# Norms of the last three stages: the variance as rows, the power on 128 columns, the rows spread by DMA

## The chip, the cores and the metric

One core of one Trainium2 chip. The metric is the device time of one execution in microseconds, less being better. All times here are of the kernel as a whole.

## The reference

Four stages run one after the other on 4096 tokens of 128 channels. Each one adds its result to its input and normalises the sum over the channels (no scale or offset):

```python
x = _layernorm(x + _L0_attn_ref(x, ...))
x = _layernorm(x + _L0_ffn_ref(x, ...))
x = _layernorm(x + _L1_attn_ref(x, ...))
x = _layernorm(x + _L1_ffn_ref(x, ...))

def _layernorm(x, axis=-1, eps=1e-05):
    m = jnp.mean(x, axis=axis, keepdims=True)
    v = jnp.var(x, axis=axis, keepdims=True)
    return (x - m) / jnp.sqrt(v + eps)
```

Stage 0 is a decaying linear attention with a gate. Stage 1 is a mixture of 32 experts (8 per token) with a shared one. Stage 2 is a causal linear attention with 16 heads of 64. Stage 3 is a mixture of 16 experts (4 per token) with a shared one.

## The kernel before, in words

The activations lie transposed in `XT`, with the 128 channels on partitions and the 4096 tokens along rows. They are worked through in 8 groups of 512 tokens, stage by stage. A group's main work is a list of units. Its tail (the residual sum, the norm, and the routing for the next expert stage) runs as steps that are hooked between the units of the next group. `schedule` walks the same lists for every engine, and `TAIL` and `TAIL2_AT` say at which unit a step stands. For stages 1 and 3 `TAIL` holds pairs of a name and the number of units since the step before it (`placed` adds them up). For stage 2 `TAIL2_AT` names the unit directly. An engine runs its queue in order, so the place of a step in its list decides what waits behind it.

Stages 1 and 3 handle two experts at a time as a pair (16 and 8 pairs, and one for the shared expert). A pair has four units: gate, up, weight, down. Full fp32 precision is reached by splitting both operands into a high and a low part and adding three products (`product`, L674 to L678): high times high, high times rest, rest times high. For the hidden layer ACT makes `h_hi` (L1041) and GpSimd the rest `h_lo` (L1590), and the down product, three pairs later, waits for `h_lo` (L762). ACT also makes the Silu (L1121), and VectorE multiplies it in (L1350, L1325). TensorE's matmul at L809 spreads the routing weights by a selector.

Stage 2 handles chunks of 128 tokens: features q and kv, transposed keys (kT, L847), scores (sc, L861) that VectorE masks (L1391), numerator (num, L874 and L883), denominator (den, L890 and L895), state update (U, L902). The denominators go to DRAM and back over all partitions by DMAs on SyncE (L638, L644), and VectorE multiplies by them at L1363. After the norm of stage 2 come the router's logits (L1000), the scores (L1210) and nine routing parts on VectorE. All of these are hooked into the next group too.

The norm's tail, in stages 1 to 3, has these steps. All weights that write the residual are centred beforehand, so the sum `r` has mean zero and only its variance is needed.

- `r`: VectorE adds `XT` and bank 6 (L1557). `sq`: ACT squares it (L1204).
- `var`: four matmuls (`variance`, L935), whose weights are 128 tokens' columns of `sq` and whose moving operand is one column of 1/128. The result is 128 x 4 in bank `T`, tokens on partitions.
- `ve`: VectorE adds eps (L1561). `pow`: GpSimd raises it to -1/2 on 128 x 4 (L1687).
- `bc`: four matmuls (`spread`, L941) against the identity turn this into rows, the same on all partitions, in `T`.
- `xo`: VectorE multiplies `r` by `T` into `XT` (L1564). In stage 3 SyncE then stores the group (L666).

Each fp32 matmul appears in the profile as two records of TensorE (PE) and two weight loads (PEld).

Of the kernel before, what the change touches and what calls it, by code (L numbers as in the profile page):

```python
# [25 lines left out]
ALU = mybir.AluOpType  # L26
# [3 lines left out]
P = 128  # L30
# [3 lines left out]
GROUP = 512  # L34
NG = TOK // GROUP
CH = 128
# [150 lines left out]
def loop2():  # L187
# [24 lines left out]
TAIL2_AT = (  # L212
    ("y0", ("num", 0, 1)), ("y1", ("num", 0, 2)), ("wo0", ("U", 0, 0)), ("wo1", ("U", 0, 1)), ("wo2", ("kv", 2, 1)),
    ("wo3", ("kv", 2, 3)), ("r", ("kT", 2, 0)), ("sq", ("kT", 2, 1)), ("var", ("num", 1, 1)), ("ve", ("num", 1, 1)),
    ("pow", ("num", 1, 1)), ("bc", ("num", 1, 3)), ("xo", ("num", 1, 3)),
    ("logit", ("kv", 3, 0)), ("sig", ("kv", 3, 1)), (0, ("kT", 3, 0)), (1, ("num", 2, 0)), (2, ("num", 2, 1)),
    (3, ("num", 2, 2)), (4, ("num", 2, 3)), (5, ("den", 2, 0)), (6, ("U", 2, 0)), (7, ("U", 2, 1)),
    (8, ("num", 3, 1)), ("cwT", ("num", 3, 3)), ("cw", ("den", 3, 0)),
)
# [30 lines left out]
def emptied(kind, g, unit):  # L250
# [8 lines left out]
    if step == "sc":  # L259
# [11 lines left out]
TAIL = (  # L271
    (),
    (("h1", 2), ("d0", 6), ("h2", 0), ("d1", 1), ("d2", 2), ("r", 3), ("sq", 1),
     ("var", 2), ("ve", 0), ("pow", 1.5), ("bc", 6), ("xo", 0)),
    tuple((name, LOOP2.index(u)) for name, u in TAIL2_AT),
    (("h1", 0), ("d0", 2), ("h2", 2), ("d1", 1.5), ("d2", 2.5), ("r", 2), ("sq", 3),
     ("var", 3.5), ("ve", 0.5), ("pow", 0), ("bc", 6), ("xo", 0)),
)
SLOTS = (tuple(slice(k, min(k + 5, NPAIR[0] + 1)) for k in range(0, NPAIR[0] + 1, 5)),
         tuple(slice(k, min(k + 3, NPAIR[1] + 1)) for k in range(0, NPAIR[1] + 1, 3)))  # L280
# [1 line left out]
DRAIN = ("h1", "d0", "h2", "d1", "d2")  # L282

ROUTE_OPS = ((2, 3, 3, 1, 1, 1, 3, 3, 4), (4, 3, 3, 3, 2, 1, 3, 3, 4))


def following(stage, g):
# [87 lines left out]
def build(nc, a, out):  # L375
    with ExitStack() as ctx:
        def sb(name, shape, dt=F32):
            return ctx.enter_context(nc.sbuf_tensor(name, shape, dt))
# [98 lines left out]
        ogb = sq  # L477
        w_mean = sb("w_mean", [P, NPAIR[0] + 1])
        var = sb("var", [P, NC])
        rstd = sb("rstd", [P, NC])  # L480
        minus_half = sb("minus_half", [P, NC])
        sg = [sb(f"sg{i}", [P, NC, RG, 8]) for i in range(2)]
# [74 lines left out]
        c_kT, c_mask = sem("c_kT_ready"), sem("c_masked_ready")  # L557
        c_num, c_yn, c_add = sem("c_numerator_ready"), sem("c_numerator_read"), sem("c_state_added")
        d_den = [sem(f"c_denominator_rows_stored{b}") for b in range(2)]
        d_rb = [sem(f"c_denominator_rows_spread{b}") for b in range(2)]  # L560
        c_den = sem("c_denominator_step")
        c_empty = {"er": c_er, "v": c_v, "kT": c_kT, "mask": c_mask, "den": c_den, "add": c_add}
# [42 lines left out]
        @block.sync  # L605
        def _(sp):
            sp.dma_start(XT[:, 0:GROUP], a["x"][:, 0:GROUP]).then_inc(d_x0, 16)
            sp.dma_start(w0[:, 0:4, :], a["aW"]).then_inc(d_w0, 16)
            sp.dma_start(cst[:, C_LAMQ:C_END], a["cst"][:, C_LAMQ:C_END]).then_inc(d_cst, 16)
            sp.dma_start(wg1_T, a["aWg1"].rearrange("e d -> d e"), allow_slow_non_contiguous=True).then_inc(d_wg, 16)  # L610
            sp.dma_start(wg2, a["aWg2"]).then_inc(d_wg, 16)
            sp.dma_start(cst[:, C_MASK0:C_LAMQ], a["cst"][:, C_MASK0:C_LAMQ]).then_inc(d_mask, 16)
            sp.dma_start(XT[:, GROUP:TOK], a["x"][:, GROUP:TOK]).then_inc(d_x, 16)
            sp.dma_start(gb[:, :], a["gb"]).then_inc(d_tail, 16)
            sp.dma_start(w_route[0][:, :], a["gw1"]).then_inc(d_tail, 16)
            sp.dma_start(rbias[0][:, :], a["gb1"]).then_inc(d_tail, 16)
            sp.dma_start(sel_stage, a["sel"]).then_inc(d_sel, 16)
            sp.dma_start(w_f[0], a["w0"]).then_inc(d_w13[0], 16)
            sp.wait_ge(init_pool, 1)
            sp.wait_ge(sel_ready, 2)  # L620
            sp.dma_start(w2[:, :, :], a["w2"]).then_inc(d_w2, 16)

            w2o_q = w2o[:, :, :].rearrange("p (q h) e -> p q h e", h=2)
            from_q = a["w2o"].rearrange("p (q i) e -> p q i e", i=2)
            for h in range(2):
                for i in range(2):
                    sp.dma_start(w2o_q[64 * i:64 * i + 64, :, h, :],
                                 from_q[64 * h:64 * h + 64, :, i, :]).then_inc(d_w2, 16)
            sp.dma_start(w_route[1][:, :], a["gw3"]).then_inc(d_w2, 16)
            sp.dma_start(rbias[1][:, :].rearrange("p (g k) -> p g k", g=RG)[:, :, 0:4],  # L630
                         a["gb3"].rearrange("p (g k) -> p g k", g=RG)).then_inc(d_w2, 16)

            def spread_denominators(g, c):

                n, turn = g * NC + c, g * 2 + c // 2
                wait_apart(sp, c_den, 2 * n + 2, passed_sp)
                wait(sp, d_rb[c % 2], 32 * turn)
                sp.dma_start(den_rows[c % 2].rearrange("q r h t -> (q r h) t"), rden[:, c % 2, :])\  # L638
                  .then_inc(d_den[c % 2], 16)
                wait_apart(sp, d_den[c % 2], 16 * (turn + 1), passed_sp)  # L640
                wait(sp, c_yT, 2 * (n - 1))
                for i in range(2):
                    src = den_rows[c % 2, :, i:i + 1, :, :].rearrange("q i h t -> i q h t")
                    sp.dma_start(rb[64 * i:64 * i + 64, c % 2, :, :, :], src.to_broadcast([64, 4, 2, CH]))\  # L644
                      .then_inc(d_rb[c % 2], 16)

            def main(stage, g, par, hook):
                if stage == 2 and isinstance(g, int) and g == 0:
                    sp.wait_ge(f_d[0], NG * (NPAIR[0] + 1))
                    sp.dma_start(w_f[1], a["w1"]).then_inc(d_w13[1], 16)  # L650
                if stage == 2:
                    for u, (step, c, _) in enumerate(LISTS2[list_of(g)]):
                        hook(u)
                        if step == "den":
                            spread_denominators(g, c)
                elif stage == 0:
                    for u in range(len(list0(g))):
                        hook(u)
                else:
                    for u in range(len(UNITS[stage])):  # L660
                        hook(u)

            def tail(stage, g, par, k):
                if k == "xo" and stage == 3:
                    sp.wait_ge(*stored(3, g))
                    sp.dma_start(out[:, cols(g)], XT[:, cols(g)]).then_inc(d_out, 16)  # L666

            schedule(sp, main, tail)
            sp.wait_ge(d_out, 16 * NG)


        @block.tensor
        def _(pe):
# [271 lines left out]
            def tail(stage, g, par, k):  # L945
# [37 lines left out]
                elif k == "var":  # L983
                    if stage:
                        wait(pe, t_xo, n)
                        wait(pe, t_cw, {1: NG, 2: g + NG, 3: 2 * NG}[stage])
                    else:
                        pe.wait_ge(t_r, n + 1)
                    pe.wait_ge(t_sq, n + 1)
                    variance(t_var)  # L990
                elif k == "bc":
                    pe.wait_ge(t_rs, n + 1)
                    spread(t_bc)
                elif k == "logit":
                    pe.wait_ge(t_xo, n + 1)
                    if stage == 0:
                        wait(pe, t_cw, g)
                    for c in range(NC):
                        at = bass.ds(g * GROUP + c * CH, CH)
                        last = pe.matmul(logits_in(stage, g)[:, c * EXPERTS[i]:(c + 1) * EXPERTS[i]], XT[:, at],  # L1000
                                         w_route[i][:, :], start=True, stop=True)
                    last.then_inc(t_logit, 1)
                elif k == "cwT":
                    if stage == 0 and g == 0:
                        pe.wait_ge(ident_ready, 1)
                    if stage == 0 and g == NG - 2:
                        pe.wait_ge(t_xo, NG)
                    pe.wait_ge(t_cwp, rn + 1)
                    for c in range(NC):
                        last = pe.transpose(weights_in(stage, g)[0:96, c * CH:(c + 1) * CH], parts[:, c, :, :], ident16[:, :])  # L1010
                    last.then_inc(t_cwt, 1)
# [210 lines left out]
        def _(dve):  # L1222
# [313 lines left out]
            def tail(stage, g, par, k):  # L1536
# [21 lines left out]
                                             in1=bank[6][:, :], op0=ALU.mult, op1=ALU.add).then_inc(t_r, 1)  # L1558
                elif k == "ve":
                    dve.wait_ge(t_var, n + 1)  # L1560
                    dve.tensor_scalar(var[:, :], T[:, 0:NC], 1e-5, None, ALU.add).then_inc(t_ve, 1)  # L1561
                elif k == "xo":
                    dve.wait_ge(t_bc, n + 1)
                    dve.tensor_tensor(XT[:, cols(g)], r[:, :], T[:, :], ALU.mult).then_inc(t_xo, 1)  # L1564
                elif isinstance(k, int):
                    route(i, rn, k)

# [8 lines left out]
        def _(pool):  # L1576
# [101 lines left out]
            def tail(stage, g, par, k):  # L1678
# [5 lines left out]
                    pool.tensor_tensor(rstd[:, :], var[:, :], minus_half[:, :], ALU.pow).then_inc(a_rs, 1)  # L1684
                elif k == "pow":
                    wait_apart(pool, t_ve, n + 1, passed_pool)
                    pool.tensor_tensor(rstd[:, :], var[:, :], minus_half[:, :], ALU.pow).then_inc(t_rs, 1)  # L1687

            pool.memset(rbias[1][:, :], PAD).then_inc(init_pool, 1)
            pool.memset(minus_half[:, :], -0.5).then_inc(init_half, 1)  # L1690
# [79 lines left out]
```

## Time and profile before

| what | value |
|---|---|
| median of 3 runs | 1434.13 us (1426.01 to 1434.76) |
| the profiled execution | 1428.41 us |
| its span, first to last instruction | 1426.6 us |
| its mean granted TensorE clock | 0.973 of full speed |
| busy in the span | PE 1321.9 us (93%), PEld 948.8 (67%), DVE 869.0 (61%), ACT 629.0 (44%), POOL 374.0 (26%) |

PE is TensorE's matmuls, PEld its weight loads, DVE VectorE, ACT ScalarE, POOL GpSimd, SP SyncE. Stage 1 lies at about 305 to 640 us of the span, stage 2 at about 640 to 1215 us, stage 3 behind it. The durations of the rows come from this one execution. "idle before, releaser" in brackets is how long the engine stood idle ahead of the instruction, and what ended that.

### The profile page before, as it was taken

The page shows a single profiled execution, that of the slowest core. Times are in us where ns is not written, and L with a number is a line of the kernel's source. Part 1 is how long each engine was busy: PE and PEld are TensorE (multiplying, and loading weights), DVE is VectorE, ACT ScalarE, POOL GpSimd, SP SyncE. Part 2 cuts the span into 40 slices and gives each one's busy share as a digit, 9 for nine tenths or more (in the row PEclk, how much of TensorE's full clock was granted, in tenths as well). Part 3 has the DMA queues.
Part 4 walks back from the last instruction along what each step waited for, and adds up shares of the span by engine and source line. Part 5 has one row for each costly group of instructions (what it writes and reads, how often), then busy time and mean ns, then how long its engine had stood idle before and what let it go on. Part 6 is the DMA issues. An engine that isn't in the chain of part 4 may idle for free.

```text
span 1426.6 us, 28334 instructions
## 1 busy us (share of the span) xinstructions
PE 1321.9 (93%) x11314; PEld 948.8 (67%) x11314; DVE 869.0 (61%) x2082; ACT 629.0 (44%) x1140; POOL 374.0 (26%) x341
## 2 busy tenths in 40 slices
PE   6999888889999999989999999999999996799997
PEld 4666555567777777757767666666767674477775
DVE  4578778587655555545547475747575754755553
ACT  4433333354454444565535354444444431444443
POOL 1111111135656555540000000000000000256564
PEclk9999998799999999999999999999999997999999
DMA  6110000000000000010111010111111111000000
GB/s 236 43 20 2 1 2 1 1 1 1 1 1 0 1 0 1 1 50 18 42 30 44 25 50 23 47 26 44 30 40 30 39 35 34 1 8 16 8 16 15
DMA packets 27802, 35.05 MB, mean 25 GB/s; under 512 B 4016, under 2 KB 25528, under 8 KB 26936
## 3 DMA queue, kind: packets, MB, share of 16 engines
q1 hardware_dynamic: 27672, 33.25, 8.2%
q8 instruction: 90, 1.47, 0.4%
q14 instruction: 40, 0.33, 0.1%
HBM read 29.05 MB, written 4.19 MB: 23 GB/s over the span
## 4 chain that ended last, share of the span: by engine, by line
PE 74%; DVE 12%; issue 6%; ACT 4%; POOL 3%; DMA 1%; DVEq 0%; POOLq 0%; SPq 0%; ACTq 0%
PE bank L676 13%; PE bank L678 11%; PE bank L677 11%; PE bank L883 5%; PE bank L861 4%; PE bank L979 4%; PE bank L725 4%; PE bank L874 3%; PE bank L809 3%; PE bank L941 3%; PE bank L902 2%; PE bank L935 2%; PE bank L895 2%; PE bank L847 2%; DVE probs L1263 1%
## 5 line engine op out<-in xcount | busy, mean ns | idle before, releaser
L1350 DVE TENSOR_TENSOR ft<-fs,bank 128x512 f32<-128x512 f32 x192 | 132.0, 687 | 186.7 <-PE bank L678 185.0
L1121 ACT ACTIVATE fs<-bank 128x512 f32<-128x512 f32 x208 | 124.5, 598 | 272.3 <-PE bank L678 272.3
L1590 POOL TENSOR_TENSOR h_lo<-y_or_h,h_hi 128x512 fp32r<-128x512 f32 x144 | 185.6, 1291 | 215.9 <-ACT h_hi L1041 215.4
L676 PE MATMUL bank<-x_hi_r,w_hi 128*128 128x512 f32 x480 | 206.5, 430 | 14.5 <-DVE arena L1363 9.7
L678 PE MATMUL bank<-x_hi_r,w_lo 128*128 128x512 f32 x480 | 192.3, 401 | 0.0
L677 PE MATMUL bank<-x_lo,w_hi 128*128 128x512 f32 x480 | 191.6, 399 | 0.0
L1144 ACT ACTIVATE fs<-bank 128x512 f32<-128x512 f32 x128 | 77.1, 603 | 168.8 <-PE bank L678 168.8
L1391 DVE TENSOR_TENSOR probs<-bank,cst 128x512 f32<-128x512 f32 x128 | 82.1, 684 | 71.0 <-PE bank L861 70.7
L1263 DVE TENSOR_TENSOR probs<-bank,cst 128x512 f32<-128x512 f32 x128 | 85.0, 686 | 63.9 <-PE bank L725 62.6
L676 PEld LDWEIGHTS bank<-x_hi_r,w_hi 128*128 128x128 f32 x480 | 92.1, 192 | 43.9 <-issue 13.2
L676 PE MATMUL bank<-h_hi,w_hi 128*128 128x512 f32 x208 | 114.0, 548 | 4.6 <-POOL h_lo L1590 4.4
L1584 POOL TENSOR_TENSOR x_lo<-XT,x_hi_r 128x512 fp32r<-128x512 f32 x24 | 30.9, 1288 | 327.6 <-ACT x_hi_r L1031 327.6
L678 PEld LDWEIGHTS bank<-x_hi_r,w_lo 128*128 128x128 f32 x480 | 92.0, 192 | 21.9
L677 PEld LDWEIGHTS bank<-x_lo,w_hi 128*128 128x128 f32 x480 | 92.2, 192 | 18.7 <-issue 1.2
L1590 POOL TENSOR_TENSOR h_lo<-arena,h_hi 128x512 fp32r<-128x512 f32 x64 | 82.8, 1294 | 76.5 <-ACT h_hi L1041 76.5
L1041 ACT ACTIVATE h_hi<-y_or_h 128x512 fp32r<-128x512 f32 x144 | 88.8, 623 | 18.0 <-DVE y_or_h L1325 16.9
L1687 POOL TENSOR_TENSOR rstd<-var,minus_half 128x4 f32<-128x4 f32 x32 | 34.9, 1091 | 230.3 <-DVE var L1561 230.3
L725 PE MATMUL bank<-arena 64*128 64x256 f32 x512 | 76.5, 420 | 17.1 <-DVE arena L1242 11.4
L1325 DVE TENSOR_TENSOR y_or_h<-ft,bank 128x512 f32<-128x512 f32 x136 | 91.8, 679 | 0.1
L809 PE MATMUL bank<-CW,sel 96*128 96x512 bf16 x192 | 76.3, 397 | 15.8 <-DVE y_or_h L1325 15.7
L1135 ACT ACTIVATE arena<-bank 128x512 f32<-128x512 f32 x64 | 34.7, 594 | 117.1 <-PE bank L883 117.1
L883 PE MATMUL bank<-probs,v 128*64 128x128 f32 x1024 | 85.1, 288 | 0.0
(198 smaller groups left out, 2637.1 us busy)
## 6 DMA issues: line engine op xcount, KB each, us to landing
arena<-den_rows SPq DMA_DIRECT2D x64, 256.0 KB, 5.5
w_ffn<-in_w SPq DMA_DIRECT2D x1, 3264.0 KB, 20.2
den_rows<-rden SPq DMA_DIRECT2D x32, 64.0 KB, 1.5
out<-XT SPq DMA_DIRECT2D x8, 256.0 KB, 2.1
XT<-in_x SPq DMA_DIRECT2D x1, 1792.0 KB, 9.1
w_ffn<-in_w SPq DMA_DIRECT2D x1, 1728.0 KB, 7.1
w<-in_w SPq DMA_DIRECT2D x1, 1536.0 KB, 6.7
w<-in_sel SPq DMA_DIRECT2D x1, 1152.0 KB, 13.3
```

What stands on the lines that cost most here:

```text
L676: pe.matmul(out_, w, x, start=start, stop=False)
L677: pe.matmul(out_, w, x_rest, start=False, stop=False)
L678: return pe.matmul(out_, w_rest, x, start=False, stop=stop)
L725: last = pe.matmul(bank[RING0[(j + h) % len(RING0)]][:, t * CH:(t + 2) * CH], k0[mine % 2][rows, t0], qbd[mine % 2][rows, c % NC, 4 * (m % ...
L809: pe.matmul(bank[4 + s % 2][:, :], sel[i][:, s, :], CW[:, cols(g)], start=True, stop=True).then_inc(f_w[i], 1)
L883: last = pe.matmul(bank[4 + h][64 * i:64 * i + 64, o_], v2[:, c % 2, head, 0:D2], probs[:, c % 2, head, :], start=False, stop=True)
L1041: act.activation(h_hi[:, s % 3, :], fh[s % 3], ACT.Copy).then_inc(f_hh[i], 1)
L1121: act.activation(fs[:, s % 2, :], bank[s % 2][:, :], ACT.Silu).then_inc(f_s[i], 1)
L1263: dve.tensor_tensor(probs[:, n % 2, 4 * m:4 * m + 4, :], bank[RING0[j % len(RING0)]][:, :].rearrange("p (h t) -> p h t", h=4), mask0[:, 4 ...
L1325: dve.tensor_tensor(fh[s % 3], ft[:, s % 2, :], bank[4 + s % 2][:, :], ALU.mult).then_inc(f_h[i], 1)
L1350: dve.tensor_tensor(dst, fs[:, s % 2, :], bank[2 + s % 2][:, :], ALU.mult).then_inc(f_t[i], 1)
L1590: pool.tensor_tensor(h_lo[:, s % 3, :], fh[s % 3], h_hi[:, s % 3, :].bitcast(F32), ALU.subtract).then_inc(f_hl[i], 1)
```

## The change

In stage 1, stage 2 and stage 3, except for the very last group of stage 3, the norm works with tokens along rows:

- `var`: four matmuls with 32 equal columns of 1/128 as weights and 128 tokens of `sq` as the moving operand. Chunk c writes partitions 32c to 32c+31, so the result is 128 x 128 in `T`, each row of a quarter the same.
- `ve` and `pow` run on 128 x 128 instead of 128 x 4.
- `bc` is gone. SyncE issues four DMAs in its place, each from one partition (0, 32, 64, 96) of the power's result to all 128 partitions of a new tile `rstd_wide`, 64 KB written by each.
- `xo` waits for the DMAs and takes its second input from `rstd_wide` in SBUF, not from PSUM.
- The places: in stage 1 `xo` moves from unit 24 to unit 32, in stage 3 from 23 to 30. In stage 2 it moves from ("num", 1, 3) to ("kv", 3, 1), and the logits, the scores and the first routing part one to three units back.

```diff
-    ("pow", ("num", 1, 1)), ("bc", ("num", 1, 3)), ("xo", ("num", 1, 3)),
-    ("logit", ("kv", 3, 0)), ("sig", ("kv", 3, 1)), (0, ("kT", 3, 0)), (1, ("num", 2, 0)), (2, ("num", 2, 1)),
+    ("pow", ("num", 1, 1)), ("xo", ("kv", 3, 1)),
+    ("logit", ("kv", 3, 3)), ("sig", ("kT", 3, 0)), (0, ("kT", 3, 1)), (1, ("num", 2, 0)), (2, ("num", 2, 1)),
...
-     ("var", 2), ("ve", 0), ("pow", 1.5), ("bc", 6), ("xo", 0)),
+     ("var", 2), ("ve", 0), ("pow", 1.5), ("xo", 14)),
...
-     ("var", 3.5), ("ve", 0.5), ("pow", 0), ("bc", 6), ("xo", 0)),
+     ("var", 3.5), ("ve", 0.5), ("pow", 0), ("bc", 0), ("xo", 13)),
...
+def rows_by_dma(stage, g):
+
+    return stage > 0 and not (stage == 3 and g == NG - 1)
...
+        var_rows, rstd_rows, rstd_wide = sb("var_rows", [P, CH]), sb("rstd_rows", [P, CH]), sb("rstd_wide", [P, GROUP])
...
+                n = tails(stage, g)
+                if k == "pow" and rows_by_dma(stage, g):
+                    sp.wait_ge(t_rs, n + 1)
+                    sp.wait_ge(t_xo, n)
+                    for c in range(NC):
+                        sp.dma_start(rstd_wide[:, c * CH:(c + 1) * CH],
+                                     rstd_rows[32 * c:32 * c + 1, None, :].to_broadcast([1, P, CH])).then_inc(d_rows, 16)
...
-                    variance(t_var)
-                elif k == "bc":
+                    if rows_by_dma(stage, g):
+                        for c in range(NC):
+                            last = pe.matmul(T[32 * c:32 * c + 32, 0:CH], mean_w[:, 0:32], sq[:, c * CH:(c + 1) * CH],
+                                             start=True, stop=True)
+                        last.then_inc(t_var, 1)
+                    else:
+                        variance(t_var)
+                elif k == "bc" and not rows_by_dma(stage, g):
...
-                    dve.tensor_scalar(var[:, :], T[:, 0:NC], 1e-5, None, ALU.add).then_inc(t_ve, 1)
+                    if rows_by_dma(stage, g):
+                        dve.tensor_scalar(var_rows[:, :], T[:, 0:CH], 1e-5, None, ALU.add).then_inc(t_ve, 1)
...
-                    dve.wait_ge(t_bc, n + 1)
-                    dve.tensor_tensor(XT[:, cols(g)], r[:, :], T[:, :], ALU.mult).then_inc(t_xo, 1)
+                    if rows_by_dma(stage, g):
+                        dve.wait_ge(d_rows, 64 * (n - NG + 1))
+                        spread_rstd = rstd_wide
+                    else:
+                        dve.wait_ge(t_bc, NG + 1 if stage else g + 1)
+                        spread_rstd = T
+                    dve.tensor_tensor(XT[:, cols(g)], r[:, :], spread_rstd[:, :], ALU.mult).then_inc(t_xo, 1)
...
-                    pool.tensor_tensor(rstd[:, :], var[:, :], minus_half[:, :], ALU.pow).then_inc(t_rs, 1)
+                    if rows_by_dma(stage, g):
+                        wait(pool, d_rows, 64 * (n - NG))
+                        pool.tensor_tensor(rstd_rows[:, :], var_rows[:, :], minus_half[:, 0:1].to_broadcast([P, CH]),
+                                           ALU.pow).then_inc(t_rs, 1)
+                    else:
+                        pool.tensor_tensor(rstd[:, :], var[:, :], minus_half[:, :], ALU.pow).then_inc(t_rs, 1)
```

## Rows read from the trace of the kernel before

**Rows 1.** The page, part 4: shares of the chain that ended last.

```profile
PE 74%; DVE 12%; issue 6%; ACT 4%; POOL 3%; DMA 1%; DVEq 0%; POOLq 0%; SPq 0%; ACTq 0%
```

**Rows 2.** Busy time by stretch, stage 1 and stage 2: PE, PEld, DVE, ACT, POOL, clock, DMA share.

```profile
335.00:640.00 305.00, 298.18 (x1331) 222.82 (x1329) 169.68 (x276) 152.84 (x275) 175.25 (x144) 0.99 0.02 7
...
660.00:1215.00 555.00, 530.13 (x6612) 377.25 (x6606) 329.40 (x844) 236.79 (x449) 18.56 (x14) 0.98 0.14 36
```

**Rows 3.** The chain of waits, stage 1: start us, us, what.

```profile
345.45 0.78 PE bank L935 x8
346.24 0.34 PE bank L676
...
349.13 0.24 PE bank L678
...
350.30 0.89 PE bank L941 x8
```

**Rows 4.** TensorE weight loads in order of time, stage 3: start us, us.

```profile
1356.55 0.10 PEld L809 LDWEIGHTS bank<-CW,sel 96*128 96x128 bf16 x1 [0.28 <-issue]
1357.24 0.97 PEld L941 LDWEIGHTS bank<-cst,rstd 128*128 128x128 f32 x8 [0.59 <-POOL rstd L1687]
1358.13 0.19 PEld L676 LDWEIGHTS bank<-h_hi,w_hi 128*128 128x128 f32 x1
...
1360.33 0.20 PEld L676 LDWEIGHTS bank<-h_hi,w_hi 128*128 128x128 f32 x1
```

**Rows 5.** The chain of waits, stage 2: start us, us, what.

```profile
736.71 0.98 PE bank L935 x8
...
741.60 1.09 PE bank L941 x8
```

**Rows 6.** Instructions in order of time: a column-tiled run, and entry to one.

```profile
149.83 1.76 PE L746 MATMUL bank<-probs,v 128*32 128x128 f32 x32
...
748.30 0.55 PEld L902 LDWEIGHTS bank<-v,cst 128*64 128x64 f32 x16 [0.35 <-issue]
```

**Rows 7.** Groups of GpSimd instructions by line, whole span.

```profile
L1687 POOL TENSOR_TENSOR rstd<-var,minus_half 128x4 f32<-128x4 f32 x32 | 34.9, 1091 | 230.3 <-DVE var L1561 230.3
...
L1617 POOL TENSOR_TENSOR arena<-arena,cst 128x256 f32<-128x256 f32 x16 | 11.6, 726 | 45.6 <-DVE arena L1242 45.6
L1608 POOL TENSOR_TENSOR arena<-arena,cst 128x512 f32<-128x512 f32 x8 | 10.2, 1274 | 44.2 <-DVE arena L1242 44.2
```

**Rows 8.** Instructions in order of time, stage 1, group 0.

```profile
347.93 1.02 POOL L1687 TENSOR_TENSOR rstd<-var,minus_half 128x4 f32<-128x4 f32 x1
...
349.89 1.28 POOL L1590 TENSOR_TENSOR h_lo<-y_or_h,h_hi 128x512 fp32r<-128x512 f32 x1 [0.95 <-ACT h_hi L1041]
...
351.65 0.68 DVE L1564 TENSOR_TENSOR XT<-r,bank 128x512 f32<-128x512 f32 x1
...
352.47 0.58 PE L676 MATMUL bank<-h_hi,w_hi 128*128 128x512 f32 x1
```

**Rows 9.** Instructions in order of time, stage 3, the group of the weight loads above.

```profile
1356.55 0.62 ACT L1041 ACTIVATE h_hi<-y_or_h 128x512 fp32r<-128x512 f32 x1
...
1358.43 0.69 DVE L1564 TENSOR_TENSOR XT<-r,bank 128x512 f32<-128x512 f32 x1 [0.94 <-PE bank L941]
```

**Rows 10.** DMA issues of the page, and one line of SyncE (ns min/median/max).

```profile
arena<-den_rows SPq DMA_DIRECT2D x64, 256.0 KB, 5.5
...
den_rows<-rden SPq DMA_DIRECT2D x32, 64.0 KB, 1.5
...
L638 SPq DMA_DIRECT2D den_rows<-rden x32: 319/325/339, 662.8 to 1194.1; - x32
```

**Rows 11.** One line of VectorE, both inputs in SBUF: duration ns min/median/max.

```profile
L1550 DVE TENSOR_TENSOR arena<-sq,gate x8: 691/1386/1389, 56.9 to 287.9; 128x512 f32<-128x512 f32 x8
```

**Rows 12.** Instructions in order of time, stage 2.

```profile
738.17 1.39 POOL L1687 TENSOR_TENSOR rstd<-var,minus_half 128x4 f32<-128x4 f32 x1 [23.17 <-DVE var L1561]
...
751.04 0.69 DVE L1385 SCALAR_TENSOR_TENSOR cst<-ft,fs 128x512 f32<-128x512 f32 x1 [0.47 <-ACT ft L1145]
```

More of the change, by code:

```diff
@@ L559, in build @@
         d_den = [sem(f"c_denominator_rows_stored{b}") for b in range(2)]
+        d_rows = sem("rstd_rows_spread")
         d_rb = [sem(f"c_denominator_rows_spread{b}") for b in range(2)]
@@ L1560, in tail @@
                     dve.wait_ge(t_var, n + 1)
-                    dve.tensor_scalar(var[:, :], T[:, 0:NC], 1e-5, None, ALU.add).then_inc(t_ve, 1)
+                    if rows_by_dma(stage, g):
+                        dve.tensor_scalar(var_rows[:, :], T[:, 0:CH], 1e-5, None, ALU.add).then_inc(t_ve, 1)
+                    else:
+                        dve.tensor_scalar(var[:, :], T[:, 0:NC], 1e-5, None, ALU.add).then_inc(t_ve, 1)
                 elif k == "xo":
-                    dve.wait_ge(t_bc, n + 1)
-                    dve.tensor_tensor(XT[:, cols(g)], r[:, :], T[:, :], ALU.mult).then_inc(t_xo, 1)
+                    if rows_by_dma(stage, g):
[5 more added lines that the diff above has]
+                    dve.tensor_tensor(XT[:, cols(g)], r[:, :], spread_rstd[:, :], ALU.mult).then_inc(t_xo, 1)
                 elif isinstance(k, int):
@@ L1686, in tail @@
                     wait_apart(pool, t_ve, n + 1, passed_pool)
-                    pool.tensor_tensor(rstd[:, :], var[:, :], minus_half[:, :], ALU.pow).then_inc(t_rs, 1)
+                    if rows_by_dma(stage, g):
+                        wait(pool, d_rows, 64 * (n - NG))
+                        pool.tensor_tensor(rstd_rows[:, :], var_rows[:, :], minus_half[:, 0:1].to_broadcast([P, CH]),
+                                           ALU.pow).then_inc(t_rs, 1)
+                    else:
+                        pool.tensor_tensor(rstd[:, :], var[:, :], minus_half[:, :], ALU.pow).then_inc(t_rs, 1)
             pool.memset(rbias[1][:, :], PAD).then_inc(init_pool, 1)
```

## The prediction

> **What bounds the kernel now.** I read four views in this order. The chain that ended last, by engine, gives TensorE 74% and VectorE 12% [rows 1]. Busy time by stretch then says where the path is TensorE without a gap: in stage 1 it is busy 298.2 of 305 us at a granted clock of 0.99, in stage 2 530.1 of 555 us at 0.98, and GpSimd, which makes h_lo in stage 1, is busy 175 us there and almost idle in stage 2 [rows 2]. So an instruction taken from TensorE is worth about its own time if what feeds it can move up as well. The chain of waits around one norm prices the two pieces that the change touches [rows 3, 4, 5], and the instructions in order of time show how tight the feeders are [rows 8, 9, 12].
>
> **The change part by part.** It concerns 23 norms: 8 in stage 1, 8 in stage 2 and 7 in stage 3.
>
> *The four matmuls of `spread` go.* Stage 1: eight records (each fp32 matmul is two) take 0.89 us of the chain [rows 3]. That is 8 x 0.89 = 7.1 us. Stage 3 pays more: the load of the selector's weights starts at 1356.55, the spread's first only at 1357.24, 0.59 us of it a wait for the power, and the next product at 1358.13. Without the spread that product would load directly behind the selector's (0.10 us later), so 1.58 - 0.10, some 1.45 us, goes per norm [rows 4], 7 x 1.45 = 10.2 us. Stage 2: 1.09 us [rows 5], 8.7 us. Sum 26.0 us.
>
> *The variance turns round.* Now eight records with 128-wide weights: 0.78 us and 0.11 us more in the product behind it (0.34 against 0.24), 0.89 us; in stage 2 0.98 us [rows 3, 5]. After: eight records of 32-wide weights and 128 columns in four column tiles. The nearest row has this form: 32 of them in 1.76 us from the first start to the last end, about (1.76 - 0.27)/31 = 0.048 us each (0.27 us, one record's own length, is my estimate for the tail), so 0.38 us for eight [rows 6]. Coming from products of full width costs more: the load in the other row sits 0.35 us behind, of which I count 0.27 us [rows 6]. So 0.65 us where the stream is full-width (stages 1 and 3), a gain of 0.25 us, and 0.45 us in stage 2, where the neighbours are tiled already, a gain of 0.5 us. 15 x 0.25 + 8 x 0.5 = 7.8 us. From both sides: 0.2 us if the tiles run four at a time, 1.1 us if both ends pay and nothing overlaps; that is +10 or -9 us about this term.
>
> In a sentence apart: the Trainium skill (TensorEngine Tiling, Key Properties) says that changing the tiling mode drains the engine; the 0.35 us of [rows 6] agrees, and a drain at both ends would be the lower gain.
>
> *The power grows from 4 to 128 columns.* This is the term that decides, and no row has it. 128x4 takes 1.02 us [rows 8]. The multiplications on 256 and 512 columns take 726 and 1274 ns, so 2.14 ns per column over a base of 178 ns [rows 7]. Lower end: the 0.83 us that the power has over that base is paid once, and the columns cost 2.14 ns: 1.01 + 124 x 0.0021 = 1.3 us. Upper end: all of it is per column, 0.83/4 = 0.207 us: 0.18 + 128 x 0.207 = 26.7 us. I take 1.5 us, near the lower end, because all rows of GpSimd have a base and a flat slope, and the upper end would be a slope 97 times the measured one; I hold the choice loosely. What stands behind the power on GpSimd is the next h_lo, and TensorE waits for that. Stage 1: the power starts at 347.93, the next h_lo at 349.89 when ACT releases it; it ends at 351.17, and its product runs at 352.47, which is 351.58 once the spread's 0.89 us is gone [rows 8]. So the power may take 1.96 + 0.41 = 2.37 us before TensorE waits. Stage 3: it ended at about 1357.2 and so began near 1356.2 [rows 4]; h_hi is ready at 1356.55 + 0.62 = 1357.17 [rows 9], the h_lo behind it would end 1.29 us later, and its product loads at 1360.33 - 1.45 = 1358.88 [rows 4]. Here the cover is 1.0 + 0.4 = 1.4 us. At 1.5 us stage 1 pays nothing and stage 3 0.1 us: 7 x 0.1 = 0.7 us. Stage 2 has no h_lo.
>
> *Four DMAs on SyncE.* A like issue takes 0.325 us [rows 10], so the last leaves 1.3 us after the power. In stages 1 and 3 SyncE has nothing else but the output's store behind them. In stage 2 the denominators' DMAs are queued behind the wait for the power, but their own wait ends only after the chunk's remaining numerator and denominator units; the last of the four is long issued unless the power takes over 6 us. Landing is unseen for one row read 128 times: 1.5 us for 64 KB, 5.5 us for 256 KB and 512-byte pieces [rows 10]. I take 2.1 us, nearer to the row of equal size, and keep both ends.
>
> *xo later, from SBUF.* Stage 1: xo moves 8 units of 0.58 us, from 351.65 to 351.65 + 4.64 - 1.14 = 355.15, against data at 347.68 + 1.5 + 1.3 + 2.1 = 352.6 [rows 8]: no wait. Stage 3: 7 units, 1358.43 + 4.06 - 1.70 = 1360.8 [rows 9], against about 1356.0 + 4.9 = 1360.9: a wait of 0.1 us, hidden. Stage 2: xo goes from behind the first score masks to the place where VectorE idles 0.47 us before 751.04, some 12.5 us after the power's start (738.17) [rows 12]; the data is long there. VectorE's dense stretch behind it gets 0.68 - 0.47 = 0.2 us; the logits' 1.0 us of TensorE moves into that stretch, where TensorE has about as much slack. 8 x 0.2 = 1.6 us, bounds -8 and +8 us.
>
> *The port.* Today xo reads one input from PSUM; then it reads both from SBUF. The line of VectorE with two SBUF inputs took 691 ns at best and 1386 ns in the median [rows 11], and in stage 2 the power itself took 1.39 us where it met such an instruction [rows 12] instead of 1.02. With GpSimd busy 57% of stage 1, one of the two is late by up to 0.7 us in about half of the 15 cases, of which the cover of 0.41 us takes most: 15 x 0.15 = 2.3 us; bounds 0 and 10 us.
>
> Here a rule of the Trainium skill speaks against the change: SBUF - State Buffer, Who interferes with whom, says that a VectorE instruction with two SBUF inputs and a GpSimd instruction that reads SBUF exclude each other for the whole instruction. Rows 11 agree. Taken in full for every one of the 15 it would be the 10 us.
>
> The eps addition on 128 columns instead of 4 is about 0.1 us on an idle VectorE, and nothing.
>
> *Sum.* -26.0 - 7.8 + 0.7 + 1.6 + 2.3 = -29.2 us. In stage 2 TensorE is not alone on the path (24.9 of its 555 us idle, and VectorE holds 12% of the whole chain [rows 1, 2]), so I count its 12.7 us at three quarters: +3.2 us. That leaves -26 us. The profiled execution took 1428.4 us (span 1426.6) and the runs had a median of 1434.1, 0.4% above. By the one the sum gives 1402, by the other 1408; I say 1405.
>
> **Rivals.**
>
> *The power is priced by the column (slower).* Place: GpSimd's queue, ahead of h_lo. For a power of P us TensorE waits P - 2.37 in each of 8 norms and P - 1.4 in each of 7, together 15 P - 28.8 us, against 26 saved. It turns at P = 3.7 us, 22 ns per column. At P = 6 us (40 ns) the sum is +35 us, 1467; at the upper end stage 2 waits as well (26.7 - 7.2 us, 8 times, 156 us) and it is +500 us, 1930. For it: four columns already cost 0.83 us above an ordinary operation, and nothing shows that this is a fixed cost. Against it: only that it would be far off every other slope. Chance 0.38, half of it above 1480 us.
>
> *The gain is eaten (no change).* The four DMAs all read single partitions. With a landing of 5.5 us in place of 2.1, data in stage 3 is 1356.0 + 1.5 + 1.3 + 5.5 = 1364.3, 3.5 us behind xo's turn. VectorE's product for the hidden layer stands behind xo, so up to 7 x 3.5 = 24 us return, and the sum is -2: 1429. Or the power takes 2.5 to 3.5 us. For it: no row shows such a transfer. Against it: xo is late in stages 1 and 2 anyway. Chance 0.2. Beside it, and no part of the sum: the Trainium skill (SBUF - State Buffer, Door 1: The DMA port swizzle) gives one partition's port 27 GB/s, which by my estimate is 2.4 us for the 64 KB of one row, and 4.8 us where two rows share a port; that is the same rival.
>
> **How the numbers follow.** Forecast (power at most 2.5 us, DMAs prompt) 0.42, no change 0.2, slower 0.38. The forecast's own range is 1397 to 1418. The whole range goes from 1397 to 1480: it leaves out 0.03 below and about 0.17 above, where the power would cost over 50 ns a column. A measurement of this kernel tells about 1% from no change. Faster by more than that 0.42, within it 0.2, slower 0.38.
>
> **What would show it.** GpSimd's power on 128x128: under 2.4 us is right, over 3.7 us and the forecast is wrong in sign. TensorE's waits for h_lo in stages 1 and 3: as before if right, growing by P - 2.4 per norm if not. The chain in stage 1: no spread, the variance at about 0.65 us. VectorE's wait ahead of xo, released by a DMA: none in stages 1 and 2, tenths in stage 3. xo at 0.68 us, in some norms up to 1.4. The denominators' DMAs unmoved.

## The result, and the profile after

The changed kernel took 1971.9 us (median; 1967.8 to 1973.0) against 1430.9 us: ratio 1.3775, interval 1.3739 to 1.3811. It is 541 us slower where 1405 us was forecast, and it lies far above the range. The sign was wrong, and it was the rival that says so: the power is priced by the column.

The page, busy time of the engines and the clock in 40 slices:

```profile
PE 1365.4 (69%) x11130; PEld 961.8 (49%) x11130; DVE 871.1 (44%) x2082; ACT 633.6 (32%) x1140; POOL 824.8 (42%) x341
...
PEclk9999989878977798989888897979796777777776
```

TensorE's share fell from 93% to 69% though it had fewer instructions, and in most slices of the last three stages the clock fell below nine tenths of full speed: TensorE stands still often. GpSimd more than doubled, from 374 to 825 us. The groups of GpSimd (count | busy us, mean ns | idle before) say with what:

```profile
L1717 POOL TENSOR_TENSOR rstd_rows<-var_rows,minus_half 128x128 f32<-128x128 f32 x23 | 479.1, 20832 | 192.2 <-DVE var_rows L1582 192.2
...
L1720 POOL TENSOR_TENSOR rstd<-var,minus_half 128x4 f32<-128x4 f32 x9 | 9.1, 1007 | 38.3 <-DVE var L1584 38.3
```

23 powers on 128x128 took 20.8 us each, 479 us in all; the nine that stayed on 128x4 took 1.0 us [rows 7, 8]. One norm of stage 1 in order of time (start us, us, engine, what, idle ahead of it and its releaser), to be read beside [rows 8]:

```profile
346.61 20.73 POOL L1717 TENSOR_TENSOR rstd_rows<-var_rows,minus_half 128x128 f32<-128x128 f32 x1
367.31 2.49 POOL L1618 TENSOR_TENSOR h_lo<-y_or_h,h_hi 128x512 fp32r<-128x512 f32 x2
...
368.62 0.80 PE L690 MATMUL bank<-h_hi,w_hi 128*128 128x512 f32 x1 [18.37 <-POOL h_lo L1618]
369.21 0.63 PE L691 MATMUL bank<-h_lo,w_hi 128*128 128x512 f32 x1
...
372.18 0.40 PE L692 MATMUL bank<-x_hi_r,w_lo 128*128 128x512 f32 x1
...
367.36 4.08 SPq L676 DMA_DIRECT2D rstd_wide<-rstd_rows  x4
...
377.77 0.69 DVE L1592 TENSOR_TENSOR XT<-r,rstd_wide 128x512 f32<-128x512 f32 x1 [2.82 <-DMA rstd_wide<-rstd_rows]
```

The power holds GpSimd until 367.3. TensorE stands still for 18.37 us until h_lo comes: the prediction's formula for a power of P us, P - 2.37, gives 20.73 - 2.37 = 18.36. Then TensorE runs its first nine products or so at 0.43 us intervals instead of 0.23. The stretches of this norm (span, PE, PEld, DVE, ACT, POOL busy, clock, DMA share, GB/s) show why:

```profile
349.00:367.00 18.00, 1.24 (x6) 0.58 (x4) 2.28 (x6) 1.11 (x2) 18.00 (x1) 0.67 0.00 0
367.00:372.00 5.00, 3.38 (x8) 2.71 (x9) 0.00 (x0) 0.42 (x1) 2.79 (x3) 0.50 0.45 18
372.00:378.00 6.00, 5.22 (x22) 3.54 (x21) 2.44 (x6) 2.42 (x5) 2.59 (x2) 0.99 0.51 31
```

In the stretch in which TensorE starts again the clock is at 0.50, the lower of the two levels (1.2 GHz), and in the next one at full speed. And at 377.8 xo starts, 10.4 us after the power's end: the second part of the loss. The waits, in total us, times, longest, and the DMAs (KB, us to landing; ns of an issue, min/median/max), to be read beside [rows 10]:

```profile
DVE XT L1592 <- DMA rstd_wide<-rstd_rows: 417.9, 23, 27.2
...
PE bank L690 <- POOL h_lo L1618: 268.9, 18, 18.9
...
PE bank L1020 <- DVE XT L1592: 185.3, 8, 28.4
```

```profile
arena<-den_rows SPq DMA_DIRECT2D x64, 256.0 KB, 5.3
rstd_wide<-rstd_rows SPq DMA_DIRECT2D x92, 64.0 KB, 6.6
...
L676 SPq DMA_DIRECT2D rstd_wide<-rstd_rows x92: 469/601/2277, 367.4 to 1943.9; - x92
...
DMA to landing us min/median/max: 4.5/6.6/8.8
```

An issue takes 0.60 us where I had 0.325, and the landing 6.6 us in the median where I had 2.1. xo waits for the last of the four, which in the norm shown leaves 1.9 us after the power's end and lands 8.5 us later. The last line of the waits is for the norms of stage 2: there no h_lo stands behind the power, but TensorE's logits need xo and wait for it, 23 us on average in 8 norms.

What the change was made for did come: there is no spread, and the variance's eight records take 0.43 us from first start to last end, with a gap ahead of the loads like that of [rows 6] (0.36 us, there 0.35):

```profile
344.05 0.16 PEld L1006 LDWEIGHTS bank<-sq,cst 128*32 128x32 f32 x8 [0.36 <-issue]
344.05 0.43 PE L1006 MATMUL bank<-sq,cst 128*32 128x128 f32 x8
```

To compare stages I use the distance between the starts of the residual sum on VectorE (L1557 before, L1577 after) of successive groups, in us. Each row is one profiled execution. The passage is the distance from the last residual sum of stage 2 to the first of stage 3; the last norm of stage 2 runs in it.

| kernel | stage 1 | stage 2 | passage | stage 3 | median of the runs |
|---|---|---|---|---|---|
| before | 41.0 | 70.4 | 37.5 | 23.5 | 1427 to 1431 |
| after | 62.6 to 64.2 | 92.8 to 93.8 | 66.9 | 48.6 to 49.9 | 1971.9 |
| e1_pow4 | 42.9 to 44.5 | 72.4 to 74.2 | 48.7 | 28.8 to 30.2 | 1523.1 |
| e5_ports | 39.8 | 69.1 | 42.5 | 25.4 to 25.8 | 1424.2 |
| e10_sameport | 42.9 to 44.3 | 72.2 to 73.8 | 48.3 | 28.6 to 30.2 | 1518.4 |
| e6_later | 39.8 | 69.1 | 44.9 | 21.6 | 1403.7 |
| e4_tile | 40.6 | 69.8 | 38.4 | 23.0 | 1420.3 |
| e8_after_ports | 59.7 to 61.2 | 89.3 to 90.4 | 63.6 | 43.9 | 1888.4 |
| e9_power_only | 62.0 to 63.4 | 91.7 to 92.4 | 61.4 | 45.6 to 46.8 | 1932.8 |
| v3_tspread | 40.6 | 71.4 to 72.6 | 43.4 | 23.0 | 1442.6 |
| v4_stages13 | 40.6 | 70.5 | 41.4 | 23.0 | 1425.4 |

### The profile page after: what moved, and what is told of

It reads as the page before. It is cut to its first block and busy times, and to the rows that moved or that the text cites. A ratio compares the mean times of both kernels' runs of the same rounds, so it can differ in the third digit from the quotient of the medians.

```text
span 1969.3 us, 28103 instructions
## 1 busy us (share of the span) xinstructions
PE 1365.4 (69%) x11130; PEld 961.8 (49%) x11130; DVE 871.1 (44%) x2082; ACT 633.6 (32%) x1140; POOL 824.8 (42%) x341
## 5 line engine op out<-in xcount | busy, mean ns | idle before, releaser
L1717 POOL TENSOR_TENSOR rstd_rows<-var_rows,minus_half 128x128 f32<-128x128 f32 x23 | 479.1, 20832 | 192.2 <-DVE var_rows L1582 192.2
L690 PE MATMUL bank<-h_hi,w_hi 128*128 128x512 f32 x208 | 125.3, 602 | 269.1 <-POOL h_lo L1618 268.9
L690 PE MATMUL bank<-x_hi_r,w_hi 128*128 128x512 f32 x480 | 219.6, 458 | 36.8 <-DVE arena L1370 23.3
L692 PE MATMUL bank<-x_hi_r,w_lo 128*128 128x512 f32 x480 | 202.4, 422 | 0.0
L691 PE MATMUL bank<-x_lo,w_hi 128*128 128x512 f32 x480 | 201.9, 421 | 0.0
L1592 DVE TENSOR_TENSOR XT<-r,rstd_wide 128x512 f32<-128x512 f32 x23 | 15.9, 692 | 417.9 <-DMA rstd_wide<-rstd_rows 417.9
L690 PEld LDWEIGHTS bank<-h_hi,w_hi 128*128 128x128 f32 x208 | 46.9, 226 | 280.3 <-POOL h_lo L1618 278.1
L1020 PE MATMUL bank<-w_route,XT 128*128 128x32 f32 (+1 forms) x128 | 23.6, 327 | 185.3 <-DVE XT L1592 185.3
L690 PEld LDWEIGHTS bank<-x_hi_r,w_hi 128*128 128x128 f32 x480 | 100.2, 209 | 73.0 <-DVE arena L1370 25.9
L1020 PEld LDWEIGHTS bank<-w_route,XT 128*128 128x128 f32 x128 | 22.1, 260 | 191.3 <-DVE XT L1592 188.8
```

What stands on the lines that cost most here:

```text
L690: pe.matmul(out_, w, x, start=start, stop=False)
L691: pe.matmul(out_, w, x_rest, start=False, stop=False)
L692: return pe.matmul(out_, w_rest, x, start=False, stop=stop)
L1717: pool.tensor_tensor(rstd_rows[:, :], var_rows[:, :], minus_half[:, 0:1].to_broadcast([P, CH]), ALU.pow).then_inc(t_rs, 1)
```

## The experiments

**e1_pow4 and e2_pow64: the power on fewer columns.**

```diff
-pool.tensor_tensor(rstd_rows[:, :], var_rows[:, :], minus_half[:, 0:1].to_broadcast([P, CH]), ALU.pow)
+pool.tensor_tensor(rstd_rows[:, 0:4], var_rows[:, 0:4], minus_half[:, 0:1].to_broadcast([P, 4]), ALU.pow)
```

(0:64 in e2_pow64; `rstd_rows` is set to 1 at the start.)

> The changed kernel, but the power runs on 4 of the 128 columns (the other 124 keep the value 1, so the norms are not the reference's). Theory A (two causes: the power, 20.8 us each, and behind it 10.4 us of DMAs: four issues of 0.6 us and a landing of 6.6 us): the power takes 1.0 us, the data of xo stands 11.4 us after its start, against xo's place at 7.5 us in stage 1 and 5.0 us in stage 3; VectorE waits 3.9 us x 8 and 6.4 us x 7, 76 us, of which up to all comes back, against 26 us saved: 1430 to 1480 us, over the kernel before. Theory B (the power alone is the cause, the DMAs are hidden): 1400 to 1408 us, as I had forecast for a cheap power.

> The changed kernel with the power on 64 of the 128 columns (the rest keeps the value 1). If its price is a straight line through the two points known (4 columns 1.007 us, 128 columns 20.83 us), 0.160 us per column, it takes 1.007 + 60 x 0.160 = 10.6 us, and the kernel loses 23 x 10.2 = 235 us against the changed one: about 1737 us. If the long form alone were slow (another path above some length) it would lie off the line, near 1 us or near 20 us.

e2_pow64 took 1740.9 us (one run), 1737 had been expected. Its line of the power (ns min/median/max):

```profile
L1717 POOL TENSOR_TENSOR rstd_rows<-var_rows,minus_half x23: 10519/10522/10899, 347.3 to 1700.6; 128x64 f32<-128x64 f32 x23
```

4, 64 and 128 columns take 1.007, 10.52 and 20.72 us: 0.159 us per column in both halves, on a base of 0.37 us. That is a straight line. e1_pow4 took 1523.1 us, ratio 1.0651 (1.0595 to 1.0708). So even with a power of 1.0 us the change is 95 us slower than the kernel before. Theory B falls, and with it the idea that one wrong number explains the result. Theory A had the mechanism but was short by 43 us over its upper end. The landing in us, VectorE's wait ahead of xo and TensorE's behind it:

```profile
DMA to landing us min/median/max: 4.5/6.4/9.1
...
DVE XT L1592 <- DMA rstd_wide<-rstd_rows: 107.2, 23, 7.2
...
PE bank L1020 <- DVE XT L1592: 28.2, 8, 8.9
```

VectorE waits 107 us ahead of xo; 95 us and the 26 us that should have been saved are 121. What I had left out of theory A is in stage 2: its groups take 72.4 to 74.2 us against 69.1 in e5_ports, where I had expected the data in time. There TensorE's logits wait for xo, 28.2 us in 8 norms, where e5_ports has 6.7 us in two.

**e5_ports and e10_sameport: which partitions the DMAs read.** The rows of a quarter are equal, so any of its 32 partitions will do.

```diff
-rstd_rows[32 * c:32 * c + 1, None, :].to_broadcast([1, P, CH])      # partitions 0, 32, 64, 96
+rstd_rows[36 * c:36 * c + 1, None, :].to_broadcast([1, P, CH])      # e5_ports: 0, 36, 72, 108
```

e10_sameport reads 0, 35, 64 and 99.

> The kernel with the power on 4 columns, with the four DMAs reading partitions 0, 36, 72 and 108 instead of 0, 32, 64 and 96 (the rows of a quarter are equal). Theory C: two rows that share a port of SBUF (the Trainium skill, SBUF - State Buffer, Door 1: The DMA port swizzle, puts partitions 0 to 3 with 32 to 35, and 64 to 67 with 96 to 99) serialise their reads; then the landing falls from 6.6 us to about 4.3 us and xo's waits shrink by some 2 us each, 20 to 40 us in the time. Theory D: the landing is set by the 512 pieces of 512 bytes (as in the denominators' DMAs, 5.3 us) and stays within 0.5 us; the time stays within 5 us.

> The kernel with the power on 4 columns, its DMAs reading partitions 0, 35, 64 and 99: four different partitions, not all at the start of a quarter, but in pairs on one port by the rule of theory C (0 with 35, 64 with 99). If the port is what counts, the landing is 6.4 us as with 0, 32, 64 and 96, and the time 1515 to 1530 us. If reading at the start of each quarter was the trouble, the landing is 4.1 us as with 0, 36, 72 and 108, and the time 1424 us.

e5_ports took 1424.2 us (ratio 0.9975, 0.9959 to 0.9992), 99 us less than e1_pow4. e10_sameport took 1518.4 us (1.0641, 1.0619 to 1.0664). The landings, first of e5_ports, then of e10_sameport:

```profile
DMA to landing us min/median/max: 3.7/4.1/5.4
```

```profile
DMA to landing us min/median/max: 4.5/6.3/8.9
```

Four different partitions, paired as theory C pairs them, are as slow as the change's own; four that it puts on four ports land in 4.1 us. So it is the pairing that counts, and it is worth 94 to 99 us here. The rule of the Trainium skill (SBUF — State Buffer, Door 1: The DMA port swizzle), by which partitions 0 to 3 share a port with 32 to 35 and 64 to 67 with 96 to 99, agrees with all three runs; that the place where the reads meet is the port is its account, the runs show the pairs. My expectation of 20 to 40 us was too low: the waits ahead of xo go from 107 to 36 us, and the mean granted clock from 0.94 to 0.97, against 0.98 in the kernel before. The median issue stays at 0.60 us; only the longest falls, from 2.4 to 1.6 us.

**e6_later: xo later.**

```diff
-     ("var", 2), ("ve", 0), ("pow", 1.5), ("xo", 14)),
+     ("var", 2), ("ve", 0), ("pow", 1.5), ("xo", 16)),
...
-     ("var", 3.5), ("ve", 0.5), ("pow", 0), ("bc", 0), ("xo", 13)),
+     ("var", 3.5), ("ve", 0.5), ("pow", 0), ("bc", 0), ("xo", 18)),
```

> The kernel with the power on 4 columns and source partitions 0, 36, 72, 108, with xo two units later in stage 1 and five units (2.9 us) later in stage 3. If what is left of the loss is VectorE waiting ahead of xo in stage 3 (its groups took 25.6 us against 23.5 before, those of stage 1 39.8 against 41.0), the groups of stage 3 fall to about 22 us and the time to 1398 to 1408 us, which is what my forecast had for a cheap power and prompt DMAs. If something else costs time in stage 3 (the first input's port, TensorE's lower clock by itself), it stays above 1415 us.

1403.7 us, ratio 0.9822 (0.9794 to 0.9850). The groups of stage 3 fell from 25.6 to 21.6 us. With a short power, four ports and this place the change gives 24 us, near the 26 that the prediction had worked out for a short power and prompt DMAs. It is not a kernel to keep: 124 of 128 columns of its power are missing.

One forecast cost can be read here. In all seven norms of stage 3 xo now takes 1.65 to 1.68 us, beside h_lo:

```profile
1280.04 2.99 POOL L1618 TENSOR_TENSOR h_lo<-y_or_h,h_hi 128x512 fp32r<-128x512 f32 x2 [1.02 <-ACT h_hi L1061]
1280.21 1.68 DVE L1592 TENSOR_TENSOR XT<-r,rstd_wide 128x512 f32<-128x512 f32 x1
...
1283.09 0.19 PEld L690 LDWEIGHTS bank<-h_hi,w_hi 128*128 128x128 f32 x1 [0.22 <-POOL h_lo L1618]
```

GpSimd pays too: two h_lo take 2.99 us there, where one takes 1.3. The price for the kernel is small but not shown to be nothing. Behind each such xo two loads of TensorE wait for h_lo, 0.24 and 0.22 us, and the kernel before has only one such wait at that place.

**e4_tile: the variance alone.**

```diff
-                    variance(t_var)
+                    if stage > 0 and not (stage == 3 and g == NG - 1):
+                        for c in range(NC):
+                            last = pe.matmul(T[32 * c:32 * c + 32, 0:CH], mean_w[:, 0:32], sq[:, c * CH:(c + 1) * CH],
+                                             start=True, stop=True)
+                        last.then_inc(t_var, 1)
+                    else:
+                        variance(t_var)
```

> The kernel before, with only the variance turned round to four 32-column tiles; eps, power and spread go on with four columns of its result as before, so the norms are not the reference's. My forecast's term: 0.25 us saved in 15 norms and 0.5 us in 8, 7.8 us in all, 1423 us. The rival (both ends of the tiled run pay a gap): 0 to 9 us more, 1430 to 1440 us.

1420.3 us, ratio 0.9928 (0.9901 to 0.9956), so 10.3 us saved, 6 to 14 by the interval (the two medians lie 7.5 us apart): the term of 7.8 us holds, and a loss is excluded.

**e9_power_only: the power without the DMAs.**

```diff
+                    if stage > 0 and not (stage == 3 and g == NG - 1):
+                        pool.tensor_tensor(scratch[:, :], mean_w, minus_half[:, 0:1].to_broadcast([P, CH]), ALU.pow)
                     pool.tensor_tensor(rstd[:, :], var[:, :], minus_half[:, :], ALU.pow).then_inc(t_rs, 1)
```

> The kernel before, with nothing changed but a power on 128x128 of a constant into a scratch tile ahead of each of the 23 powers on 128x4; it computes the reference. It prices the power without the DMAs. TensorE waits for the spread: 20.7 us less the room it has today, 0.9 us in stage 1, none in stage 3, about 2.0 us in stage 2: 8 x 19.8 + 7 x 20.7 + 8 x 18.7 = 453 us, 1880 us; somewhat more, up to 1930 us, if the granted clock falls during the waits as it did in the changed kernel (0.844). If the power also shuts VectorE out of its two-input instructions in stage 2, more than that.

1932.8 us, ratio 1.3537 (1.3493 to 1.3578): a bare power costs the kernel before 505 us, 22 us for each 20.7 us. That is above the 453 us of the sum, as in its upper case. The line shows how long TensorE and its loads waited for the power; it adds the two up, so TensorE alone stood about half of it. Three stretches of one norm follow (columns as above):

```profile
  POOL rstd L1690: 920.3, 56
...
347.00:367.00 20.00, 0.73 (x4) 0.26 (x2) 2.11 (x5) 0.26 (x1) 20.00 (x2) 0.60 0.00 0
367.00:372.00 5.00, 4.87 (x17) 4.00 (x18) 0.97 (x2) 1.12 (x2) 1.59 (x3) 0.57 0.01 3
372.00:378.00 6.00, 6.00 (x28) 4.53 (x27) 4.50 (x9) 2.32 (x5) 3.52 (x3) 1.00 0.00 0
```

Again the clock is low in the standstill and in the stretch behind it, 0.60 and 0.57, and the groups are in the mean 1.8, 2.9 and 2.0 us longer in stages 1, 2 and 3 than the stall alone explains (stage 1: 41.0 + 19.8 = 60.8, measured 62.6). Eight or nine products at 0.43 us instead of 0.23, as in the changed kernel, are 1.6 to 1.8 us. So the lower clock has the right size for most of this, but no run holds it fixed.

**e8_after_ports: the changed kernel with the four ports, whole.** The edit is that of e5_ports.

> The changed kernel whole, with only the four source partitions changed to 0, 36, 72 and 108; it computes the reference. If the DMAs come in series behind the power, each norm gains about what it gained with the short power (4.6 us per group in stage 1, 3 to 4 in stages 2 and 3): 1870 to 1900 us. If the power's stall of TensorE hides them, the gain is under 20 us: 1950 us or more.

1888.4 us, ratio 1.3215 (1.318 to 1.325): 83 us better than the change, on average 2.9, 3.5 and 5.3 us per group in stages 1, 2 and 3. So the DMAs stand in series behind the long power as they do behind the short one.

**v2_cols, v3_tspread, v4_stages13: can anything of it be had?** The power is cheap only on 128x4. v2_cols keeps it so and spreads by way of DRAM:

```diff
+                    sp.dma_start(rstd_dram[0].rearrange("c p -> p c"), rstd[:, :],
+                                 allow_slow_non_contiguous=True).then_inc(d_col, 16)
+                    sp.wait_ge(d_col, 16 * (n - NG + 1))
+                    sp.wait_ge(t_xo, n)
+                    sp.dma_start(rstd_wide[:, :], rstd_dram[:, :, :].rearrange("o c p -> o (c p)").to_broadcast([P, GROUP]))
```

> A version that may beat both: variance in columns and power on 128x4 as in the kernel before, no spread on TensorE; SyncE stores the 512 values to DRAM and reads them back over all partitions (256 KB), xo from SBUF at the later places. It computes the reference. If both DMAs take no more than 7 us together in stage 1: the spread's 26 us less a quarter of stage 2, about 1405 us. If the store in pieces of 4 bytes is slow (over 5 us by itself) xo waits and the time is 1425 us or more.

1534.4 us, ratio 1.0739 (1.0708 to 1.077); one of its four executions took 2445.5 us, which no trace explains, and is left out of the ratio. SyncE's two issues in one norm of stage 1:

```profile
397.31 0.37 SPq L676 DMA_DIRECT2D rstd_dram<-rstd  x1
406.43 0.32 SPq L680 DMA_DIRECT2D rstd_wide<-rstd_dram  x1
```

The load leaves 9.1 us after the store of 2 KB (7.8 to 10.3 us over the 23 norms): a store in pieces of 4 bytes is slow here, the second case.

v3_tspread keeps the four columns too, spreads them by four 32-column tiles into 128x128, lets VectorE copy that to SBUF and SyncE read partitions 0, 36, 72 and 108:

```diff
-                    spread(t_bc)
+                    for c in range(NC):
+                        last = pe.matmul(T[32 * c:32 * c + 32, 0:CH], rstd[:, c:c + 1].to_broadcast([P, 32]), ident,
+                                         start=True, stop=True)
+                    last.then_inc(t_bc, 1)
...
+                    dve.tensor_scalar(rstd_rows[:, :], T[:, 0:CH], 1.0, None, ALU.mult).then_inc(t_ev, 1)
```

> A version that may beat the kernel before: variance and power on four columns as before, then the spread as four 32-column tiles (rows equal within a quarter), 128x128 of it copied to SBUF by VectorE, and four DMAs from partitions 0, 36, 72 and 108 with xo at later places. It computes the reference. The tiled form saved 10.3 us where it took the variance's place; here it saves 0.25 to 0.6 us of TensorE per norm, 7 to 12 us, less 0.3 us of VectorE: 1415 to 1424 us. If xo waits for its DMAs in stage 3 (its data comes about 7.8 us after the tiled spread, its place about 7 us) the time is no better than before, 1425 to 1435 us.

1442.6 us, ratio 1.0111 (1.0088 to 1.0135), worse than both cases. Stages 1 and 3 gained their 0.4 to 0.5 us per group; stage 2 lost 1 to 2 us per group, and the passage 5.9 us. There TensorE's logits wait for xo (total us, times, longest), where the kernel before waits once, for 0.2 us:

```profile
PE bank L1020 <- DVE XT L1593: 14.4, 8, 3.8
```

v4_stages13 is the same in stages 1 and 3 only.

> The version before (four columns, tiled spread, DMAs from partitions 0, 36, 72 and 108) in stages 1 and 3 only; stage 2 keeps the kernel before, order and all. It computes the reference. If the loss of v3_tspread was in stage 2 alone (its groups there took 71.5 us against 70.4, those of stage 1 40.6 against 41.0, of stage 3 23.0 against 23.5), this one saves 8 x 0.4 + 7 x 0.5 = 7 us: 1418 to 1423 us, a ratio of 0.995. If the earlier stages' gain is given back elsewhere, for instance by xo at 1.68 us in stage 3, it is the same as before within 2 us.

1425.4 us, ratio 0.9974 (0.9958 to 0.9990): 0.26% or 3.7 us faster than the kernel before, the interval just clear of 1, and half of what was expected. Stages 1 and 3 did gain what they should. The passage took 41.4 us against 37.5 in the two profiled executions, though the code between the two points is the same; TensorE's granted clock was at 0.50 over 10 us of it where it was 0.64 to 0.67 before. Why it fell lower is not shown. Of the versions that leave nothing out it is the only one below the kernel before.

## Why the prediction was wrong

Runs that differ by one step each take the loss apart, each step given its place in this order (the ports, for one, are worth 99 us with the short power and 83 with the long): before 1427.9 beside the experiments; structure, four ports, late xo and a short power (e6_later) 1403.7, -24; the change's own places (e5_ports) 1424.2, +20; its source partitions (e1_pow4) 1523.1, +99; its power on all columns (after) 1971.9, +449.

1. *The power.* This is the step that failed. "1.5 us, near the lower end, because all rows of GpSimd have a base and a flat slope". It took 20.7 us, 0.159 us per column. The bounds were right, 1.3 and 26.7 us, and the choice between them was an argument by likeness: a copy and multiplications say what reading and writing a column costs, not what a power does. The row that was nearest in kind had 0.83 us of its 1.0 us above the ordinary base for four columns, and read at face value that is the upper bound, 0.207 us per column. It belonged nearer to that end, and the range with it.
2. *What stands behind it.* The mechanism held: stage 1 waits P - 2.37 us, 18.36 to 18.37 measured; stage 3 P - 1.4 = 19.3, 18.9 measured. Only seven norms of stage 1 pay it, not eight: the last one's power falls into the first group of stage 2, where no h_lo waits. The rival's sum by its own formula is still too low: with P = 20.7 it gives 15 x 20.7 - 28.8 - 26 + 8 x (20.7 - 7.2) = 364 us, so about 1795 us. The other 177 us are above all the DMAs in series behind the power and the lower clock after each standstill, which that formula did not have. e8_after_ports shows that the DMAs' pairing alone is 83 us of them; e9_power_only, without the DMAs, is 52 us above its stalls.
3. *The DMAs.* Mis-sized: issue 0.60 us for 0.325, landing 6.6 us for 2.1 in the median and 8.5 for the last one, and my upper bound of 5.5 us did not hold it. Its rival ("the gain is eaten") had only stage 3 waiting and returned 24 us. e1_pow4 loses 121 us against the forecast, in all three stages. The rule of the Trainium skill (SBUF — State Buffer, Door 1: The DMA port swizzle) that pointed at it stood in the prediction, beside the sum; my estimate from its figure, 4.8 us for two rows on one port, was itself short of the measured landing.
4. *The spread and the variance.* About right: e4_tile saves 10.3 us for 7.8. In e6_later the groups are 1.2, 1.3 and 1.9 us shorter in stages 1, 2 and 3, for 1.1, 1.0 and 1.6 to 1.7 in the sum. That the whole, 24 us, comes so near to the 26 is in part luck: the passage gives back 7.4 us, 5.4 of it TensorE waiting for xo, which the sum did not have, and e6_later's places for xo are not the change's.
5. *The port of xo.* The form was right, how often depends on the place. In the changed kernel no xo was longer than 0.69 us. In e6_later all seven of stage 3 took 1.65 to 1.68 us; in v3_tspread and v4_stages13 six of stage 1 took up to 1.08 us as well. What it costs the kernel was not measured by itself; the waits behind it are tenths of a us each.
6. *xo's place and stage 2.* Its own shift was harmless: 69.1 us per group in e5_ports against 70.4, a gain of 1.3 us, where the sum had 1.0. In stage 3 the place was tight: the sum had 0.1 us of wait with a landing of 2.1 us, and with 4.1 us (e5_ports) the change's places cost 20 us against e6_later's.

## What to carry to other kernels

Where an operation is to grow thirtyfold and its price per column is unseen, take its own row above the engine's ordinary base as per-column until a run shows otherwise; here a loss of 450 us stood against a gain of 26. Use the lanes: 512 values are 4 columns on 128 partitions, and the row layout makes GpSimd compute each of them 32 times. When several DMAs read single partitions at once, try other source partitions; here the index alone was worth 83 to 99 us.

## What the runs showed of the hardware that I had not expected

- GpSimd's power costs 0.37 us and 0.159 us per column of fp32, at 4, 64 and 128 columns alike.
- Four broadcasts of 64 KB, each out of one partition, land in 6.3 to 6.6 us in the median out of partitions 0, 32, 64, 96 or 0, 35, 64, 99, and in 4.0 to 4.1 us out of 0, 36, 72, 108.
- A long power on GpSimd does not shut VectorE out. In stage 2 of the changed kernel 29 instructions with 128x512 elements and two inputs in SBUF ran wholly inside powers, all at their usual 0.68 to 0.69 us. Four of them stood in one power:

```profile
913.19 21.09 POOL L1717 TENSOR_TENSOR rstd_rows<-var_rows,minus_half 128x128 f32<-128x128 f32 x1 [23.30 <-DVE var_rows L1582]
...
914.98 0.69 DVE L1405 SCALAR_TENSOR_TENSOR arena<-ft,fs 128x512 f32<-128x512 f32 x1 [1.27 <-ACT ft L1165]
915.59 0.69 DVE L1383 TENSOR_TENSOR arena<-arena 128x512 f32<-128x512 f32 x1
...
920.33 0.69 DVE L1405 SCALAR_TENSOR_TENSOR arena<-ft,fs 128x512 f32<-128x512 f32 x1 [0.64 <-ACT ft L1165]
...
921.84 0.69 DVE L1405 SCALAR_TENSOR_TENSOR cst<-ft,fs 128x512 f32<-128x512 f32 x1 [0.47 <-ACT ft L1165]
```

  The rule of the Trainium skill (SBUF — State Buffer, Who interferes with whom), that such a pair excludes each other for the whole instruction, agrees with the 1.68 us beside h_lo, but not with these four rows. The power itself took 21.1 us there instead of 20.7, as the short one took 1.39 instead of 1.01 [rows 12].
- In the 5 us stretch behind a standstill of 18 us TensorE's granted clock was 0.50; products came every 0.43 us instead of 0.23.
